# A softmax normalisation split between GpSimd and ScalarE, with stages, prologue and idle products reordered

### Which function is being tuned?

```python
def layer0(x, state, ...):              # per sequence: norm, token shift, 5 mixes
    a = k_t[:, :, :, None] * v_t[:, :, None, :]
    out = jnp.einsum('bhk,bhkd->bhd', r_t, u * a + s)
    s = a + w_t[:, :, :, None] * s      # scan over 128 tokens
    ...                                 # group norm, gate, Wo, norm, feed-forward

def layer1(z1ss, u1ss, ...):
    w_heads = Wqkv @ z + Winj @ u       # other weights for positions 0-127 and 128-255 of the length
    rq = q + r_w_bias[None, :, :, None]
    score = jnp.einsum('bndi,bndj->bnij', rq, k) * SCALE
    prob = jax.nn.softmax(score, axis=-1)
    attn_vec = jnp.einsum('bnij,bndj->bndi', prob, v)
    x = Wo @ attn_vec + bo + z1ss       # then a layer norm over axis 1
```

### What was edited?

Head 0 of each pair is normalised by GpSimd as before, in one instruction of 128x512; head 1 by ScalarE, in two activations of 128x256, one for each tile of rows, with the reciprocal as scale. Each head has a semaphore of its own, and the transposition of a head waits for its own. ScalarE does it after its exponentials and the stages of slot a. Stages move in the schedule (among them `takex`, `vg`, `yst'`, `yn'`, `V11` and the scans), as do stages of the prologue, the slot of GpSimd's normalisation (after c), and VectorE's order at the start of a step. The idle products change places and go from 121 calls to 150.

```diff
--- before.py
+++ after.py
@@ -66,24 +66,26 @@
               "hi0", "hi1", "lo0", "lo1"]
 
 
-SCHEDULE = {(0, 'start'): ['ln1', 'xhat', 'split', 'red'], (0, 'a'): ['yh', 'xT'], (0, 'c'): ["Y'", 'V00', 'mixin'], (1, 'a'): ['hrstd', 'mix0', 'mix1'], (1, 'b'): ['attT', 'V01'], (2, 'a'): ['mix2'], (2, 'b'): ['dec1', "YT'"], (2, 'c'): ["yst'"], (3, 'a'): ['wo', 'xhat2'], (3, 'b'): ['dec2'], (3, 'c'): ['x2T', 'kr', 'vg', 'V10'], (4, 'a'): ['vr0', 'scan0'], (4, 'b'): ['vr1', 'vr2', "yn'"], (5, 'b'): ['V11'], (5, 'c'): ['scan1', 'scan2'], (6, 'a'): ['vr3'], (7, 'a'): ['scan3', 'kkrr'], (7, 'b'): ['takex'], (7, 'c'): ['ffn', "OT'"]}
+SCHEDULE = {(0, 'start'): ['ln1', 'split', 'xhat', 'red'], (0, 'a'): ['yh', 'xT'], (0, 'c'): ["Y'", 'V00', 'mixin'], (1, 'a'): ['hrstd', 'mix0'], (1, 'b'): ['mix1', 'V01'], (1, 'c'): ['attT'], (2, 'a'): ['mix2'], (2, 'b'): ["YT'", 'dec1'], (3, 'a'): ['wo', 'xhat2', 'dec2', "yst'"], (3, 'c'): ['x2T', 'kr', "yn'", 'V10', 'vg'], (4, 'a'): ['V11', 'vr0', 'takex', 'scan0'], (5, 'a'): ['vr1', 'scan1'], (5, 'b'): ['vr2'], (6, 'a'): ['scan2'], (7, 'a'): ['vr3', 'scan3', 'kkrr'], (7, 'c'): ["OT'", 'ffn']}
 ORDER = [name for p in range(NP) for phase in ("start", "a", "b", "c")
          for name in SCHEDULE.get((p, phase), [])]
 
 
-BEFORE = {'pro0': ['ln1', 'xhat', 'xT', 'takex', 'mixin', 'mix0', 'mix1', 'mix2', 'dec1', 'dec2', 'kr', 'vg', 'vr0', 'vr1', 'scan0', 'scan1', 'vr2', 'vr3', 'scan2', 'scan3'], 'pro1': ['ln1', 'xhat', 'red', 'yh', 'hi0', 'xT', 'mixin', 'lo0', 'hrstd', 'mix0', 'mix1', 'attT', 'mix2', 'dec1', 'wo', 'dec2', 'kr', 'xhat2', 'x2T', 'vg', 'vr0', 'scan0', 'kkrr', 'vr1', 'scan1', 'vr2', 'takex', 'hi1', 'lo1', 'ffn', 'vr3', 'scan2', 'scan3']}
+BEFORE = {'pro0': ['ln1', 'xhat', 'xT', 'mixin', 'mix0', 'takex', 'mix1', 'mix2', 'dec1', 'dec2', 'kr', 'vg', 'vr0', 'scan0', 'vr1', 'scan1', 'vr2', 'vr3', 'scan2', 'scan3'], 'pro1': ['ln1', 'xhat', 'red', 'yh', 'xT', 'hi0', 'lo0', 'mixin', 'mix0', 'hrstd', 'mix1', 'attT', 'mix2', 'dec1', 'wo', 'dec2', 'xhat2', 'kr', 'x2T', 'vg', 'vr0', 'vr1', 'takex', 'scan0', 'scan1', 'hi1', 'kkrr', 'vr2', 'scan2', 'vr3', 'ffn', 'scan3', 'lo1']}
 HOLDS = {
     "pro0": FRONT, "pro1": FRONT + BACK + ["hi0", "lo0", "hi1", "lo1"], "first": FRONT + BACK + L1_STAGES,
     "loop": FRONT + BACK + L1_STAGES + LATE, "pre": BACK + L1_STAGES + LATE, "last": L1_STAGES + LATE, "tail": LATE,
 }
 
 
-FILL = {('pro0', 'xT'): 8, ('pro0', 'mixin'): 11, ('pro0', 'mix0'): 4, ('pro0', 'dec1'): 4, ('pro0', 'dec2'): 3, ('pro0', 'vr1'): 2, ('pro0', 'vr2'): 4, ('pro1', 'red'): 8, ('pro0', 'xhat'): 2, ('pro1', 'ffn'): 2, ('pro1', 'vr0'): 5, ('pro1', 'vr3'): 5, ('pro0', 'scan1'): 4, ('pro1', 'mix2'): 5, ('pro1', 'ln1'): 3, ('pro1', 'lo0'): 5, ('pro1', 'hi1'): 5, ('pro1', 'scan1'): 6, ('pro0', 'vr0'): 2, ('pro1', 'mixin'): 2, ('pro0', 'scan3'): 2, ('pro1', 'mix1'): 4, ('pro1', 'takex'): 1, ('pro0', 'vr3'): 2, ('pro0', 'mix1'): 2, ('pro1', 'xT'): 11, ('pro1', 'scan3'): 3, ('pro1', 'x2T'): 1, ('pro0', 'scan2'): 3, ('pro1', 'yh'): 1, ('pro1', 'xhat2'): 1}
-SLOTS = {'pe': ['scores', 'a', 'project', 'turn', 'b', 'attend', 'c'], 'act': ['exp0', 'qk', 'exp1', 'a', 'b', 'turned', 'c', 'attended'], 'dve': ['max0', 'max1', 'a', 'qk', 'sums', 'b', 'turned', 'c'], 'pool': ['a', 'norm', 'c', 'b'], 'pe0': ['attend6', 'turn', 'project', 'start', 'attend7'], 'act0': ['turned', 'attend6', 'qk', 'start', 'attend7'], 'dve0': ['turned', 'qk', 'start']}
+FILL = {('pro0', 'xT'): 9, ('pro0', 'mixin'): 11, ('pro0', 'dec2'): 2, ('pro0', 'vr1'): 2, ('pro0', 'vr2'): 7, ('pro1', 'red'): 15, ('pro1', 'vr0'): 5, ('pro1', 'vr3'): 5, ('pro0', 'scan1'): 6, ('pro1', 'mix2'): 4, ('pro1', 'hi1'): 5, ('pro0', 'vr0'): 2, ('pro1', 'mixin'): 6, ('pro1', 'mix1'): 4, ('pro0', 'mix1'): 5, ('pro1', 'xT'): 11, ('pro1', 'scan3'): 11, ('pro1', 'x2T'): 1, ('pro1', 'yh'): 2, ('pro1', 'mix0'): 3, ('pro1', 'lo1'): 4, ('pro1', 'scan2'): 7, ('pro0', 'ln1'): 5, ('pro0', 'dec1'): 3, ('pro1', 'lo0'): 1, ('pro1', 'attT'): 4, ('pro0', 'scan2'): 5, ('pro1', 'scan0'): 2, ('pro0', 'scan3'): 1, ('pro0', 'vr3'): 2}
+SLOTS = {'pe': ['scores', 'a', 'project', 'turn', 'b', 'attend', 'c'], 'act': ['exp0', 'qk', 'exp1', 'a', 'norm', 'b', 'turned', 'c', 'attended'], 'dve': ['max0', 'max1', 'a', 'qk', 'sums', 'b', 'turned', 'c'], 'pool': ['a', 'c', 'norm', 'b'], 'pe0': ['attend6', 'turn', 'project', 'start', 'attend7'], 'act0': ['turned', 'attend6', 'qk', 'start', 'attend7'], 'dve0': ['turned', 'start', 'qk']}
 SECTIONS = {
     "pro0": BEFORE["pro0"], "pro1": BEFORE["pro1"], "first": ORDER, "loop": ORDER, "pre": ORDER, "last": ORDER,
     "tail": LATE,
 }
+POOL_HEADS = [0]
+ACT_HEADS = [1]
 LOOP_STEPS = B - 3
 START_STEPS = 5
 SETUP_STEPS = START_STEPS + 6
@@ -253,7 +255,7 @@
         score_s = sem("score_s")
         max_s = sem("max_s")
         prob_s = sem("prob_s")
-        norm_s = sem("norm_s")
+        norm_s = [sem(f"norm_s{h}") for h in range(2)]
         turn_s = sem("turn_s")
         probT_s = [sem(f"probT_s{h}") for h in range(2)]
         pv_s = sem("pv_s")
@@ -459,10 +461,10 @@
             def normalise(b, p):
 
                 pool.wait_ge(rden_s, NP * b + (p + 1))
-                for h in range(2):
+                for h in POOL_HEADS:
                     x = prob[:, p % 2, h, :, :]
                     r = rden[:, p % 2, h, :].rearrange("p (i o) -> p i o", o=1).to_broadcast([P, ET, E])
-                    pool.tensor_tensor(x, x, r, ALU.mult).then_inc(norm_s, 1)
+                    pool.tensor_tensor(x, x, r, ALU.mult).then_inc(norm_s[h], 1)
 
             def keep_z(section, b):
 
@@ -598,6 +600,15 @@
                                           bias=nmax[:, par, h, it:it + 1], accum_out=prob_sum[:, par, h, it:it + 1])
                 last.then_inc(prob_s, 1)
 
+            def normalise(b, p):
+
+                act.wait_ge(rden_s, NP * b + (p + 1))
+                for h in ACT_HEADS:
+                    for it in range(ET):
+                        last = act.activation(prob[:, p % 2, h, it, :], prob[:, p % 2, h, it, :], ACT.Copy,
+                                              scale=rden[:, p % 2, h, it:it + 1])
+                    last.then_inc(norm_s[h], 1)
+
             def turned(b, p):
                 act.wait_ge(turn_s, 16 * b + (2 * p + 1))
                 act.activation(probT[:, p % 2, 0, :, :], t_ps[0][:, :, :], ACT.Copy).then_inc(probT_s[0], 1)
@@ -653,6 +664,8 @@
                             exps(b, p, 0)
                         if w == "exp1":
                             exps(b, p, 1)
+                        if w == "norm":
+                            normalise(b, p)
                         if w in "abc":
                             for name in stages(section, p, w):
                                 stage(section, b, name)
@@ -1168,7 +1181,7 @@
 
             def turn_probs(first, b, p):
                 for h in range(2):
-                    pe.wait_ge(norm_s, 16 * b + (2 * p + h + 1))
+                    pe.wait_ge(norm_s[h], NP * b + (p + 1))
                     if not first:
 
                         pe.wait_ge(probT_s[h], NP * b + p)
```

### Where does the old version spend its time?

How to read it: one execution, slowest core, us unless ns; L and a number is a source line. 1 busy time by engine, 2 the same in 40 slices (tenths; PEclk the granted TensorE clock), 3 DMA queues, 4 the chain that set the end, 5 groups by cost and what they waited for, 6 DMA issues and landing times.

```text
span 587.9 us, 12648 instructions
## 1 busy us (share of the span) xinstructions
PE 550.4 (94%) x4434; PEld 459.1 (78%) x4434; DVE 407.6 (69%) x899; ACT 312.5 (53%) x980; POOL 305.1 (52%) x319
## 2 busy tenths in 40 slices
PE   8979799989999999989999899989999899999995
PEld 7968688867887788867888688867888677778763
DVE  3556976797778577886779577886779567644552
ACT  1314246753675537663575536664475556655661
POOL 3362565374736576374745566464845555342441
PEclk9979979999999899999999899999999899999999
DMA  7900000000000000000000000000000000000000
GB/s 275 409 6 1 10 1 1 3 9 10 3 1 1 28 0 0 0 0 27 0 0 0 27 0 0 0 0 27 0 0 0 18 1 1 2 11 1 1 1 18
DMA packets 6077, 13.11 MB, mean 22 GB/s; under 512 B 992, under 2 KB 4640, under 8 KB 5280
## 3 DMA queue, kind: packets, MB, share of 16 engines
q1 hardware_dynamic: 6048, 12.72, 6.0%
HBM read 11.67 MB, written 1.05 MB: 22 GB/s over the span
## 4 chain that ended last, share of the span: by engine, by line
PE 61%; DVE 16%; ACT 12%; issue 6%; POOL 4%; POOLq 0%; DVEq 0%; ACTq 0%
PE qk_ps L1138 7%; PE s_ps L1164 6%; PE qk_ps L1139 6%; ACT prob L597 6%; PE t_ps L1177 6%; PE o_ps L1189 6%; PE scr L1020 5%; PE scr L1013 5%; PE scr L1152 4%; PE scr L1198 4%; DVE states L776 4%; PE o_ps L1273 3%; DVE nmax L861 2%; POOL hrstd L447 2%; ACT chain L566 2%
## 5 line engine op out<-in xcount | busy, mean ns | idle before, releaser
L465 POOL TENSOR_TENSOR prob<-prob,rden 128x512 f32<-128x512 f32 x128 | 138.5, 1104 | 100.2 <-DVE rden L869 100.2
L597 ACT ACTIVATE prob<-s_ps,nmax 128x256 f32<-128x256 f32 x256 | 119.5, 478 | 95.3 <-DVE nmax L861 95.3
L861 DVE TENSOR_REDUCE nmax<-s_ps 128x2 f32<-128x512 f32 x128 | 81.9, 680 | 33.9 <-PE s_ps L1164 33.9
L1138 PE MATMUL qk_ps<-z_sb,wqk_sb 128*128 128x128 f32 x512 | 103.1, 283 | 1.0 <-DVE z_sb L848 1.0
L1139 PE MATMUL qk_ps<-u_sb,wqk_sb 128*128 128x128 f32 x512 | 100.0, 277 | 0.0
L1138 PEld LDWEIGHTS qk_ps<-z_sb,wqk_sb 128*128 128x128 f32 x512 | 79.0, 194 | 5.4 <-issue 1.2
L424 POOL TENSOR_TENSOR chain<-states,kr_sb 128x512 f32<-128x512 f32 x32 | 45.6, 1437 | 69.6 <-DVE states L776 69.6
L1139 PEld LDWEIGHTS qk_ps<-u_sb,wqk_sb 128*128 128x128 f32 x512 | 78.7, 194 | 0.0
L1177 PE MATMUL t_ps<-ident,prob 128*128 128x128 f32 x512 | 68.0, 275 | 2.9 <-POOL prob L465 2.9
L1189 PE MATMUL o_ps<-probT,v_sb 128*64 128x256 f32 x512 | 69.4, 392 | 0.0
L1177 PEld LDWEIGHTS t_ps<-ident,prob 128*128 128x128 f32 x512 | 58.0, 142 | 8.1 <-POOL prob L465 5.2
(11 more groups left out here) (140 smaller groups left out, 1069.4 us busy)
## 6 DMA issues: line engine op xcount, KB each, us to landing
l0w_sb<-in_l0w SPq DMA_DIRECT2D x2, 1024.0 KB, 6.5
wqk_sb<-in_wqkv SPq DMA_DIRECT2D x1, 2048.0 KB, 12.6
wqk_sb<-in_winj SPq DMA_DIRECT2D x1, 2048.0 KB, 17.0
x_sb<-in_x SPq DMA_DIRECT2D x8, 128.0 KB, 2.3
u_in<-in_ctx_in SPq DMA_DIRECT2D x8, 128.0 KB, 2.1
prob<-in_wqkv SPq DMA_DIRECT2D x1, 1024.0 KB, 19.5
probT<-in_winj SPq DMA_DIRECT2D x1, 1024.0 KB, 21.4
out_z<-o_sb SPq DMA_DIRECT2D x8, 128.0 KB, 1.7
```

What stands on the lines that cost most here:

```text
L465: pool.tensor_tensor(x, x, r, ALU.mult).then_inc(norm_s, 1)
L597: last = act.activation(prob[:, par, h, it, :], s_ps[h][:, it, :], ACT.Exp, bias=nmax[:, par, h, it:it + 1], accum_out=prob_sum[:, par, h, ...
L861: dve.tensor_reduce(nmax[:, p % 2, h, :], s_ps[h][:, :, :], AX.X, ALU.max, negate=True).then_inc(max_s, 1)
L1138: pe.matmul(dst, wqk_sb[:, 0, lt, o], z_sb[:, lt * P:(lt + 1) * P], start=True, stop=False)
```

### How fast was the old version?

| | before |
|---|---|
| time, median of 3 runs | 590.37 us (590.06 to 593.02) |
| the profiled execution, its own time | 589.66 us |
| its span | 587.9 us |
| TensorE products, busy | 550.4 us, 94% |
| VectorE, busy | 407.6 us, 69% |
| ScalarE, busy | 312.5 us, 53% |
| GpSimd, busy | 305.1 us, 52% |
| mean granted TensorE clock | 0.978 |

### What was expected?

The prediction took TensorE to bound the middle of the kernel, with only its gaps able to shrink. Its terms, 2 + 4 + 1 + 1 = 8 us gained, gave 582.4 us, with a range of 572 to 592 us.

### What happened to the run time?

New time over old: 0.972, so faster.

The changed kernel takes 574.12 us (median of 4, 573.72 to 574.94) against 590.83 us for the kernel before in the same measurement: a ratio of 0.972, with a 95% interval of 0.9698 to 0.9741, or 16.7 us. The span of the profiled execution goes from 587.9 to 571.0 us.

What follows compares the result with a forecast made beforehand.

Steps and rivals of the forecast that it cites:

- TensorE bounds the middle, and only its gaps can shrink: Middle, 235 to 295 us: TensorE busy 56.93 of 60 us; gaps about 3 us of each 60, some 22 us over the steps.
- 4 of the 11.5 us of waits for exponentials: Steady steps: reordered stages spread VectorE's and ScalarE's work, gaining 4 us of the scores' 11.5 us of waits for ScalarE's exponentials.
- 3 us were given to the split: End of the program and recurrent layer: 2 us from earlier normalised pairs and 1 us from GpSimd's lighter load.
- 2 us at the end of the program from an earlier normalised head: From 535 us on, TensorE idle 8.1 of 53 us: a pair normalised about 1.1 us earlier gains 2 us.
- 1 us from a lighter GpSimd: Recurrent layer: GpSimd's lighter load lets the layer's own steps start sooner, gaining 1 us.
- the split as such would remove little from the path in the middle: Middle: transpositions wait for GpSimd only 1.0 us, so splitting the normalisation removes little from the path.
- The prologue: 1 us expected: Prologue, TensorE idle 4.9 of 30 us: new order and 58 further idle products, mostly inside waits, gain 1 us net.
- The way to a slower kernel: Each of 64 pairs: ScalarE's wait for VectorE's reciprocal adds 0.15 us, giving 600 us; chance of over 0.5% slower 0.12.
- 474 ns as an estimate for the split's activations: ScalarE: 128 activations of 128x256 at about 474 ns, estimated from the same shape in another group, 61 us in all.

### Why was the prediction right, and where it was wrong?

**The main cause.** Two scans of the recurrent layer stood back to back on VectorE right before the softmax maxima of pair 6 (slot c of pair 5). The scores of pair 7 wait for pair 6's exponentials, and these for the maxima, so TensorE stood idle 2.04 us in a step, and in every second step its clock fell right after this gap from 2.4 to 1.2 GHz for 3.4 us. The change puts the scans behind the maxima, one in each of two pairs. With this move alone, nothing else of the change, the kernel took 576.69 us against 589.88: 13.2 of the 16.7 us. Nearly all of the rest is the prologue: with the old one and the old idle products the changed kernel took 577.56 us, 3.4 us more.

**The direction and the range were right.** The forecast was 582.4 us with 572 to 592, and 574.12 was measured. The expected gain of 8 us was half of the one that came, and 3 of the 8 us were for effects that did not show: the range held because it was wide, and not because the sum behind it was right.

**TensorE bounds the middle, and only its gaps can shrink: right in the first half, not in the second.** Its idle time in a stretch of 60 us fell from 3.1 to 1.0 us, and 12.2 of the 16.9 us by which the span shrank are idle time of TensorE. The other 4.7 us are busy time (550.4 to 545.7 us), though it runs more idle products, which take 4.0 us more: its clock had been at half for some 24 us between 30 and 535 us (6.7 and 6.8 us in the prologue and the first step, and three times 3.4 us), and there is no such stretch now. Products at half clock take longer, so busy time could shrink too.

**The term that was mis-sized: 4 of the 11.5 us of waits for exponentials.** 11.1 us went (11.5 to 0.4). The forecast gave a reordering about a third of the 11.5 us, without a look at where they stood. But they were 7 waits: six of them, 11.1 us together (0.92 us in the first step, then 2.03 to 2.05), stood ahead of the scores of pair 7 in six steps, with one cause, and one move takes all of them away; the seventh, 0.4 us, is still there. The row itself pointed to it: 7 waits of at most 2.1 us in a stretch of between six and seven steps.

**The clock in the steps was left out of the sum.** Stretches of the kernel before showed 0.97 every second time. A step in which it fell took 67.2 to 67.3 us and one without 66.3 us, so three falls cost about 3 us. 11.1 and 3 us make 14.1, near the 13.2 us of the two scans alone.

**3 us were given to the split; it brought nothing.** The forecast had 2 us at the end of the program from an earlier normalised head, and 1 us from a lighter GpSimd. From the last write of z to the end it was 65.1 us before and 65.2 us after. The second head is indeed normalised sooner there, but on ScalarE, which by that comes later to its copy of the turned probabilities, and TensorE, which waited 1.7 us for GpSimd in the last step, now waits 2.0 us for that copy. The new order with both heads still on GpSimd took 573.23 us, the changed kernel 574.12, with overlapping intervals. In the old order the split alone gave 1.6 us (588.58 against 590.16): it shortened pair 6 by 1.56 us, with the two scans at 2.84 instead of 3.64 us because GpSimd held VectorE up less, and lengthened pair 3 by 1.34 us, because ScalarE came late to its evictions. That the split as such would remove little from the path in the middle was the right half of this step.

**The prologue: 1 us expected, 3.4 us measured.** With the old prologue and the old idle products put back, the kernel took 577.56 us. TensorE had been at half clock from 32.9 to 39.6 us and from 73.8 to 80.6 us; both are at full clock now. The 58 further idle products raised their group's busy time from 35.4 to 39.4 us. Whether they or the new order of the stages hold the clock up was not tried.

**The way to a slower kernel** was ScalarE waiting for the reciprocal in each pair. It does wait, 26.8 us in sum, but the exponentials do not come late by it in the new order: the scores' wait for them is 0.4 us. In the old order it was part of what ate the gain of the split.

**Why the scans took 3.64 us.** Two scans back to back took 3.64 us in the kernel before, where they met GpSimd's two normalisations; 2.84 us with one normalisation of GpSimd there (the split alone in the old order); and 2.35 us where GpSimd was idle when they began (the new order with the two scans put back into slot c of pair 5). So 1.3 us of the 2.04 us gap go back to this hold-up, as an estimate from 3.64 and 2.35. Instruction by instruction, in the kernel before, the two engines took turns:

```profile
318.35 1.04 POOL L465 TENSOR_TENSOR prob<-prob,rden 128x512 f32<-128x512 f32 x1 [4.17 <-DVE rden L869]
...
318.76 1.71 DVE L776 TENSOR_TENSOR_SCAN states<-w_rep,chain 128x516 f32<-128x516 f32 x1
...
319.35 1.96 POOL L465 TENSOR_TENSOR prob<-prob,rden 128x512 f32<-128x512 f32 x1
...
320.40 2.00 DVE L776 TENSOR_TENSOR_SCAN states<-w_rep,chain 128x516 f32<-128x516 f32 x1
```

They end at 319.39, 320.47, 321.31 and 322.40 us, one after the other, and each that began while the other engine was at work is longer by about what was left of that work: a scan alone takes 1.22 us, a normalisation alone 1.04. The Trainium skill, page "SBUF — State Buffer", section "Who interferes with whom", says that a VectorE instruction with two SBUF inputs contends with a GpSimd instruction that reads SBUF, and that the port pair which the two share is an exclusive lock. The trace agrees: these instructions took turns, while the maxima, which read PSUM, stayed at 680 ns before against 685 ns after. In the new order the hold-up costs nothing: with a useless product on GpSimd for each pair, VectorE was 10.7 us busier and the time stayed at 573.61 us.

### What carries over to other kernels?

When a row of waits gives a total, a count and a longest wait, look whether the count is the number of steps. If it is, look for one place in the step, read there which instructions stand ahead of the late one on its in-order engine, and price the move at the whole of the waits, with the fall of the clock that follows them. Work that has slack belongs behind the instruction that others wait for, on every engine that takes part: the same two scans put back into the new order, with both heads on GpSimd, cost 36 us over it (609.15 against 573.23), because GpSimd's normalisation queued behind their products; in each of six steps TensorE then waited 3.3 us, and its clock fell during or right after each of these waits.

### What did the runs show of the hardware?

A TensorE that is busy 57.52 of 60 us (295 to 355 us of the kernel before) can still lose its clock: from 326.4 us on the granted clock was 0.50 for 3.4 us, after a gap of 2.04 us. Of the five gaps of 2.03 to 2.05 us in that kernel three were followed by such a fall and two, those that ended at 259.4 and 392.9 us, were not, so the length of the gap alone does not decide. With the gaps gone (the two scans moved in the kernel before) the clock was at 1.00 from 100 to 570 us. The changed kernel had gaps of 0.7 us in each step, and around its first scores one of 1.16 us at 70.8 us and one of 1.88 us at 77.2 us, and stayed at 1.00 from 30 to 535 us. The clock took only the levels 0.50 and 1.00; the Trainium skill, page "TensorE: Matmul & The Clock Gate", Part 1, lists these two as the states of this clock gate, 1.2 and 2.4 GHz, and the trace agrees.

When a scan on VectorE and a product on GpSimd met, the one that began later got longer and the other did not: 1.96 us for a normalisation that takes 1.04 us alone, and 1.71 and 2.00 us for scans of 1.22 us.

An activation of 128x256 from SBUF to SBUF with a scale for each partition took 505 ns, and one of the same shape from PSUM with a bias 474 ns, so 474 ns as an estimate for the split's activations was 6% short.
